# The B and C rows of a selective scan spread to all partitions by DMA from DRAM instead of by matmuls

**Trace summary.** How to read it: one execution, slowest core, us unless ns; L and a number is a source line. 1 busy time by engine, 2 the same in 40 slices (tenths; PEclk the granted TensorE clock), 3 DMA queues, 4 the chain that set the end, 5 groups by cost and what they waited for, 6 DMA issues and landing times. The chain is left out here.

```text
span 1394.7 us, 12398 instructions
## 1 busy us (share of the span) xinstructions
PE 1186.6 (85%) x3800; PEld 510.2 (37%) x3800; DVE 1127.3 (81%) x1295; ACT 839.8 (60%) x1071; POOL 583.9 (42%) x454
## 2 busy tenths in 40 slices
PE   6768888888677899988799687799888999998998
PEld 3423333332333344433343232233323333345543
DVE  7877888885999999999566679999956999995311
ACT  1148888888798888986025786566665566642100
POOL 0266666654000000000000287998856899892000
PEclk9959999999888999999799898999978999998899
DMA  6000000000000000020000000100001002010000
GB/s 263 1 1 1 2 1 2 2 2 1 16 16 30 16 27 0 0 75 1 17 0 1 0 8 8 38 16 8 8 8 38 8 14 99 8 54 19 8 23 30
DMA packets 26256, 30.35 MB, mean 22 GB/s; under 512 B 7792, under 2 KB 16240, under 8 KB 25936
## 3 DMA queue, kind: packets, MB, share of 16 engines
q1 hardware_dynamic: 26192, 29.57, 6.4%
HBM read 27.33 MB, written 2.10 MB: 21 GB/s over the span
## 5 line engine op out<-in xcount | busy, mean ns | idle before, releaser
L1098 POOL TENSOR_TENSOR arena<-arena 128x1024 f32<-128x1024 f32 x128 | 301.3, 2365 | 82.3 <-DVE arena L869 64.0
L869 DVE TENSOR_TENSOR_SCAN arena<-psum,arena 128x1024 f32<-128x1024 f32 x128 | 290.6, 2279 | 5.8 <-issue 3.5
L1700 PE MATMUL psum<-arena 128*128 128x512 f32 x512 | 264.6, 630 | 14.4 <-POOL arena L1098 14.0
L1186 ACT ACTIVATE arena<-arena 128x1024 f32<-128x1024 f32 (+2 forms) x210 | 223.9, 1106 | 50.1 <-DVE arena L702 37.3
L1354 ACT ACTIVATE psum<-arena 128x512 f32<-128x512 f32 (+1 forms) x256 | 166.1, 682 | 119.3 <-DVE arena L869 118.1
L702 DVE SCALAR_TENSOR_TENSOR arena<-arena 128x1024 f32<-128x1024 f32 (+2 forms) x182 | 207.1, 1189 | 0.0
L633 DVE TENSOR_REDUCE arena<-psum 128x1 f32<-128x512 f32 x256 | 169.8, 685 | 41.5 <-PE psum L1472 39.1
L1586 PE MATMUL psum<-arena 128*128 128x512 f32 (+1 forms) x352 | 166.2, 634 | 15.9 <-ACT arena L1221 15.9
L993 POOL TENSOR_TENSOR arena<-arena 128x4 f32<-128x4 f32 x8 | 8.9, 1114 | 376.5 <-DVE arena L526 376.5
L1700 PEld LDWEIGHTS psum<-arena 128*128 128x128 f32 x512 | 99.8, 201 | 147.1 <-issue 103.5
L1137 ACT ACTIVATE arena<-psum 128x1024 f32<-128x1024 f32 x128 | 126.1, 1021 | 39.1 <-PE psum L1490 39.0
(11 more groups left out here) (163 smaller groups left out, 1601.0 us busy)
## 6 DMA issues: line engine op xcount, KB each, us to landing
arena<-w SPq DMA_DIRECT2D x20, 256.0 KB, 3.0
arena<-w_in SPq DMA_DIRECT2D x16, 256.0 KB, 2.8
arena<-w_out SPq DMA_DIRECT2D x4, 1024.0 KB, 5.7
arena<-w SPq DMA_DIRECT2D x1, 2752.0 KB, 18.2
arena<-x SPq DMA_DIRECT2D x2, 1024.0 KB, 8.9
arena<-arena SPq DMA_DIRECT2D x128, 1.0 KB, 1.7
arena<-w_in SPq DMA_DIRECT2D x1, 2048.0 KB, 8.2
arena<-lora_b SPq DMA_DIRECT2D x1, 2048.0 KB, 10.9
```

Source lines behind the costliest of these rows:

```text
L869: V.tensor_tensor_scan(HF_[:, q % HN, :], bank(2 + 2 * (q % 2), 2), db.rearrange("p n t -> p (n t)"), 0.0, ALU.mult, ALU.add).then_inc(sca ...
L1098: G_.tensor_tensor(G[q % GN], HF_[:, q % HN, :], CR[:, 2 * p:2 * p + 2, :].rearrange("p n t -> p (n t)"), ALU.mult)\
L1186: A.activation(like(MARK[:, t % NMARK], unit), src, ACT.Sign, scale=float(SIGNS[i][0]), bias=const("edge_bias", src.shape[0])[:, i:i + 1]) ...
L1700: mm = T.matmul(bank(YS), ident, G[q % GN][:, h * S:h * S + S], start=False, stop=(p == PER - 1 and h == 1))
```

**Old kernel.**

| what | value |
|---|---|
| median of 3 runs | 1395.0 us |
| profiled execution: its own time, its span | 1396.57 us, 1394.7 us |
| granted TensorE clock, mean | 0.928 |
| PE busy | 1186.6 us (85%) |
| DVE busy | 1127.3 us (81%) |
| ACT busy | 839.8 us (60%) |
| POOL busy | 583.9 us (42%) |
| 64 row matmuls (L1649) | 759.2 to 1060.5 us |
| 128 scan instructions (L869), 2.28 us each | 789.9 to 1255.3 us |

**Reference program.**

```python
proj = hidden_states @ W_in.T
u, gate = jnp.split(proj, 2, axis=-1)
u = silu(conv(u) + conv_b)                      # causal, 4 taps
dt, Bm, Cm = jnp.split(u @ Wx.T, [32, 48], axis=-1)
dt, Bm, Cm = _rmsnorm(dt, dt_ln_w), _rmsnorm(Bm, b_ln_w), _rmsnorm(Cm, c_ln_w)
delta = softplus(dt @ Wdt.T + dt_bias)
def step(state, xs):
    d_t, B_t, C_t, u_t = xs
    dA = jnp.exp(d_t[..., None] * A)
    state = dA * state + (d_t * u_t)[..., None] * B_t[:, None, :]
    return state, jnp.einsum('bdn,bn->bd', state, C_t)
y = scan(step) + u * D_param
return (y * silu(gate)) @ W_out.T
```

**Modification.** The rows of a batch are written from `PN` to a DRAM tensor, and 16 DMAs a batch read them back, one for a pair of rows, each of 4 KB, broadcast to 128 partitions (512 KB written). The matmuls, copies and splits go. For batch 1 the engine that issues the DMAs waits, pair by pair, until the old pair has been read. The waits of the multiplications by B and C go from the copies to the DMAs.

```diff
+        ROWS = nc.dram_tensor("rows", (NB, 2, NS, S), F32, kind="Internal").ap()
...
+            def spread(buf, p, b, x, done):
+
+                rows = ROWS[b, x, 2 * p:2 * p + 2, :].rearrange("n t -> (n t)").unsqueeze(0)
+                sp.dma_start(buf[:, 2 * p:2 * p + 2, :].rearrange("p n t -> p (n t)"), rows.broadcast_to([P, 2 * S])).then_inc(done[p], 16)
+
+            def put_rows(b):
+
+                sp.wait_ge(pn_done, b + 1)
+                for x, a in enumerate((RK, 64)):
+                    sp.dma_start(ROWS[b, x], PN[b][a:a + NS]).then_inc(st_rows, 16)
+                sp.wait_ge(st_rows, 32 * (b + 1))
+
+            def next_rows(p):
+
+                q = BQ_ - PER + p
+                if q in BY_POOL:
+                    sp.wait_ge(dbp_done, BY_POOL.index(q) + 1)
+                else:
+                    sp.wait_ge(dbu_done, RANK[q] + 1)
+                spread(BR, p, 1, 0, ld_b)
+                sp.wait_ge(g_done, q + 1)
+                spread(CR, p, 1, 1, ld_c)
+
             for k in range(NK):
+                if k == 2:
+                    put_rows(0)
+                    for p in range(PER):
+                        spread(BR, p, 0, 0, ld_b)
+                        if p:
+                            spread(CR, p - 1, 0, 1, ld_c)
+                    spread(CR, PER - 1, 0, 1, ld_c)
+                if k == DC + 1:
+                    for p in range(PER - 2):
+                        next_rows(p)
                 if k >= 2:
                     sp.wait_ge(g_ps, k - 1)
                 c = k % DC
                 sp.dma_start(WG[:, k % 2], wi[:, :, DI + c * P:DI + c * P + P]).then_inc(ld_wg[k % 2], 16)
+                if k == DC + 1:
+                    for p in range(PER - 2, PER):
+                        next_rows(p)
                 if k == 4:
-                    sp.wait_ge(cs_done, NB)
+                    put_rows(1)
...
                 if k % DC == 0:
-                    dve.wait_ge(row_ev, ROW["B", k // DC, 2 * p + 1] + 1)
+                    dve.wait_ge(ld_b[p], 16 * (k // DC + 1))
...
                 if k % DC == 0:
-                    pool.wait_ge(row_ev, ROW["C", k // DC, 2 * p + 1] + 1)
+                    pool.wait_ge(ld_c[p], 16 * (k // DC + 1))
                 pool.wait_ge(scan_done, q + 1)
                 if q >= GN:
                     pool.wait_ge(ysum, q - GN + 1)
+                if q == 0:
+                    pool.wait_ge(u_done, NK)
```

More of the change, by code:

```diff
@@ L111 @@
 GATE_U = (9, 10, 11, 13)
[L112 to L134, removed]
 WO_GROUPS = [(0, (0, 1, 2, 3)), (0, (4, 5, 6, 7)), (1, (0, 1, 2, 3)), (1, (4, 5))]
@@ L201, in constants @@
     put("mean", mean)
[L202 to L205, removed]
     freq = (1.0 / 10000.0 ** (np.arange(0, HD, 2, dtype=np.float32) / np.float32(HD))).astype(np.float32)
@@ L315, in build @@
         WO = at(42024, 4 * E).rearrange("p (c n) -> p c n", c=4)
-        SS, SQ, RMS, RES2 = (at(42024 + S * k, S, SP_) for k in range(4))
-        WB = at16(42024 + S, 2 * S, SP_).rearrange("p (k t) -> p k t", k=2)
+        SS, SQ, RMS = (at(42024 + S * k, S, SP_) for k in range(3))
+        ROWS = nc.dram_tensor("rows", (NB, 2, NS, S), F32, kind="Internal").ap()
         DU = at(44072, 2 * S).rearrange("p (k t) -> p k t", k=2)
         PN = [at(45096, S, SP_), at(45096 + S, S, SP_)]
-        BS = at16(46120, S, SP_)
         AC = at(46376, P)
@@ L331, in build @@
         WD = at(51297, DI, RK)
-        CS = at16(52833, S, SP_)
-        PICK = at16(small + 144, NS * P, SP_).rearrange("p (n m) -> p n m", n=NS)
         MISC, YS, DT = 1, 6, 7
@@ L377, in build @@
                              "ms_ps", "rr_done", "pn_done"))
-        pick_done, cs_done, bs_done, row_ps, row_ev, zero_done = (
-            sem(n) for n in ("pick_done", "cs_done", "bs_done", "row_ps", "row_ev", "zero_done"))
-        hi_done, res_done, mid_done, diag_done = (sem(n) for n in ("hi_done", "res_done", "mid_done", "diag_done"))
+        zero_done, diag_done, st_rows = (sem(n) for n in ("zero_done", "diag_done", "st_rows"))
+        ld_b, ld_c = ([sem("ld_%s%d" % (x, p)) for p in range(PER)] for x in "bc")
         dt_ps, sp_done, mx_done, d_done, du_done, dup_done = (
@@ L820, in scaled_rows @@
                 V.scalar_tensor_tensor(PN[b], SS, LW[:, 0:1], RMS, ALU.mult, ALU.mult).then_inc(pn_done, 1)
[L822 to L832, removed]
             def delta(k):
@@ L884, in add_scan @@
                 V.tensor_tensor(X[:, i, :], X[:, i, :], ps, ALU.add).then_inc(x_scan, 1)
[L886 to L890, removed]
             clear(3)
@@ L895, in _ @@
                     scaled_rows(0)
-                for part in {DC + 2: (0,), DC + 3: (1, 2), DC + 4: (3,)}.get(j, ()):
-                    split(0, part)
+                    clear(5)
                 if j == NK - 2:
@@ L900, in _ @@
             times_b(0)
-            dve.wait_ge(row_ev, FRONT)
-            clear(5)
             for q in range(NQ):
@@ L916, in _ @@
                     scaled_rows(1)
-                if 13 <= q < 21 and q % 2:
-                    split(1, (q - 13) // 2)
             statistics(3, 0)
@@ L1080, in pool_times_b @@
                 if k % DC == 0:
-                    pool.wait_ge(row_ev, ROW["B", k // DC, 2 * p + 1] + 1)
+                    pool.wait_ge(ld_b[p], 16 * (k // DC + 1))
                 pool.wait_ge(du_done, k + 1)
@@ L1268, in squares @@
                     act.wait_ge(pn_done, b)
-                    act.wait_ge(cs_done, b)
-                    act.wait_ge(bs_done, b)
                 A.activation(SQ, bank((5, YS)[b])[0:SP_], ACT.Square).then_inc(sq_done, 1)
@@ L1279, in root @@
                 A.activation(RMS, RMS, ACT.Exp, scale=-0.5).then_inc(rr_done, 1)
[L1281 to L1311, removed]
             def silu_gate(k):
@@ L1361, in _ @@
                     root(0)
-                for i in ROW_J.get(j, ()):
-                    row(i)
                 silu_u(j)
-                for part in {DC + 1: (0,), DC + 2: (1, 2), DC + 3: (3,)}.get(j, ()):
-                    split(0, part)
                 if j == NK - 3:
@@ L1375, in _ @@
                         decay(0, h)
-            for i in range(ROW_J[NK - 1][-1] + 1, FRONT):
-                row(i)
             A.preload_act_table_set("natural_log_exp_and_others")
-            act.wait_ge(row_ev, FRONT)
             act.wait_ge(zero_done, 2)
@@ L1384, in _ @@
                     decay(q, h)
-                for u in (2 * q - 4, 2 * q - 3):
-                    for i in ROW_AT.get(u, ()):
-                        row(i)
                 if q == 1:
                     squares(1)
-                if 12 <= q < 20 and q % 2 == 0:
-                    split(1, (q - 12) // 2)
                 if q == 11:
@@ L1632, in mean_square @@
                 T.matmul(bank((DT, MISC)[b])[0:SP_], const("mean", SP_), SQ, start=True, stop=True).then_inc(ms_ps, 1)
[L1634 to L1650, removed]
             def delta_in(k):
@@ L1670, in _ @@
                 to_u(j, 0)
-                for i in ROW_J.get(j, ())[0:2]:
-                    row(i)
                 to_u(j, 1)
@@ L1677, in _ @@
                     mean_square(0)
-                for i in ROW_J.get(j, ())[2:]:
-                    row(i)
                 if j == DC + 3:
                     delta_in(0)
-            for i in range(ROW_J[NK - 1][-1] + 1, FRONT):
-                row(i)
             pe.wait_ge(conv_done, NK - 1)
@@ L1731, in out_group @@
                         pe.wait_ge(rr_done, NB)
-                    elif g == 1 and t == 0:
-                        pe.wait_ge(row_ev, len(ROWS))
                     else:
@@ L1750, in _ @@
                     if u == 20:
-                        pe.wait_ge(row_ev, 2 * NS)
+                        pe.wait_ge(conv_done, NK)
                         mean_square(1)
-                    for i in ROW_AT.get(u, ()):
-                        row(i)
                     for g, t, c in WO_AT.get(u, ()):
```

**Outcome.** Change in run time: -3.2%.

The kernel after the change took 1348.88 us, the median of 4 runs (1347.03 to 1352.41), against 1394.43 us before on the same chip. The ratio is 0.9676 with a 95% interval from 0.9653 to 0.9699: faster by 3.2%, about 46 us. The profiled execution took 1350.23 us, its span is 1348.4 us, and its mean granted TensorE clock 0.939 against 0.928 before.

The account below looks back on a forecast made before the run. VectorE was taken to set the pace in the scan stage, busy 58.31 us of 60. Savings of 10 to 11, 6 and 15 us, about 32 us in sum, gave 1363 us, with 1350 to 1382 us as the range.

Parts of the forecast that it names:

- The change of batches: Scan stage, 1020 to 1070 us: VectorE idles 16.5 us while copies and row matmuls wait for each other; 15 us back.
- The fall of the clock: At the switch from batch 0 to batch 1: the clock falls to 0.80, named beside the waits, without its own size.
- The first scan tiles: Start of the scans: late C rows and four split pieces of 0.68 us on VectorE, with their waits, cost 6 us.
- late C rows that hold GpSimd up: First scan tiles: GpSimd is delayed by C rows arriving late; part of the 6 us counted there.
- The end of the convolution: Tiles 11 to 15: without row matmuls waiting for ScalarE's copies, the first scan starts some 10 to 11 us earlier.
- The loads are off the path: Added broadcast loads, 8 MB a batch: at most 46 us for a batch, just fitting before the last pair is wanted.
- The strongest rival: Broadcast loads: 4 KB reads run at half rate, each batch's last pair some 35 us late, about 1430 us; slower 0.09.

**Why the prediction was right in direction and too small.**

The prediction was 1363 us with 1350 to 1382 us as its range; 1348.88 us were measured, 46 us below the kernel before where 32 were forecast, and just under the range. The main cause is the hand-over between TensorE and ScalarE. A row was spread by a matmul into a free PSUM bank (two of them in the convolution, one in the scans), and the next matmul into that bank waited until ScalarE had copied the row out. TensorE carries out its program in order, so the sums over states and the copies of the scan's input stood behind that wait, and VectorE waited for those. With the 64 matmuls and 64 copies put back into the changed kernel it took 1384.5 us; with the same work and no waits between the two engines, 1353.4 us. So the waits cost 31 us by the medians and the work about 4.5 us; the splits of batch 1 are the second part, with 11.7 us. In the profiled executions, up to the last scan, it was 24 us for the waits and 10.7 for the work; behind the scans, where the edit does not act, the execution without the waits had a higher granted TensorE clock (0.97 against 0.91, where 1 is 2.4 GHz) and was 5.3 us shorter. The Trainium skill, "PSUM — Partial Sum Buffer", section "Engine vs sequencer instructions", says that matmuls start and complete in program order; the trace agrees, with a row matmul that began after a wait of 3.79 us and the next sum over states 0.36 us behind it, not ahead of it.

- **The change of batches, forecast at 15 us, gave 25.9 us.** This is the step that failed most: the reason was right and the term mis-sized. It was read from one window of 50 us (1020 to 1070 us), in which VectorE idled 16.5 us. But the loss ran over tiles 7 to 9 of the 16 scan tiles: they took 105.5 us before and 79.6 us after, with VectorE busy 78 us in both. The row matmuls stood in tiles 7 and 8; in tile 9 TensorE waited 2.8 us for a load of `W_out`, issued late because TensorE was late, and VectorE 5.2 us behind it. The tiles at the edges of the window gained 5.6 and 5.3 us, the one in it 15.0. The reason given was copies and matmuls that wait for each other: without the waits the three tiles took 80.6 us, with them 100.4, so 19.8 of the 25.9 us are the waits and 1.0 the work. The other 5.1 us were in the kernel before alone, where the granted clock in tile 8 was 0.76 against 0.91; what made them no run separates. The fall of the clock, which the forecast named beside the waits, followed from them: without the waits the granted clock was 1.00 in all three tiles, with them 0.91 to 0.95, and after a wait of 3.79 us it was 0.53 and TensorE's pairs of matmuls took 1.91 us in place of 1.02. How much of the loss is the lower clock and how much the waiting itself, no run separates.
- **The first scan tiles, forecast at 6 us, gave 13.5 us.** This term was mis-sized too. Each row is split into three bf16 parts, and the four subtractions that this takes for batch 1 were priced at 0.68 us each, the time of one that began just ahead of GpSimd's instruction. Two of the four took 2.35 us, while GpSimd multiplied by C; the trace of the kernel before shows it as well, at 860.40 and 869.67 us. With these splits alone put back, tiles 1 and 2 took 64.2 us, against 55.2 without them and 64.5 before: 9 us for what looked like 2.7. The other 4.2 us were tile 0. The reason forecast for it, late C rows that hold GpSimd up, was not it: with the C rows there in time, by DMA, and the matmuls and copies put back the tile still took 31.3 us, and 26.9 without their waits.
- **The end of the convolution, forecast at 10 to 11 us, gave 8.0 us.** The forecast had four tiles shrink from 28.8 to about 18 us once TensorE no longer stood behind row matmuls that wait for copies. They did, to 18.4 us, and most of that was the waits: with matmuls and copies put back the four tiles took 28.75 us, without the waits 21.5. What failed is the step from there to the first scan, which was to come earlier by as much. The way from the last of these tiles to the first scan did not stay as it was: 6.0 us before, 8.4 after. In TensorE's program the copy of the scan's input stands behind the projection of tile 14, and ScalarE finished that tile late, behind a softplus and decays; VectorE waited 2.94 us for that copy. With the matmuls and copies but no waits this way took 12.0 us, so only 1.3 us of what the tiles gained by the missing waits reached the first scan.
- **The loads are off the path, as forecast.** The strongest rival, reads of the same 4 KB at half the rate of an ordinary load, did not come about: 16 loads of 512 KB ran at 405 to 423 GB/s over most of their time and had all landed 24 us after the first was issued, where 46 us were allowed, and before the first scan at 783 us. Over the change of batches VectorE waited for none. The delay given for that rival, 35 us a batch, is some 40 by its own figures: 16 loads at 5.7 us from 754 us on end at 845, and 805 was wanted.
- **The parts add up.** The matmuls and copies with their waits cost 35.7 us over the kernel after, the splits of batch 1 11.7 us; together 47.4, and 45.6 were measured. Making the change for batch 1 alone took the kernel to 1362.3 us, 33 us below the one before; in its trace the change of batches gained 24.4 us and tiles 1 and 2 9.1 us.

**What to carry to other kernels.**

When an engine that works in order has a small instruction with a hand-over to another engine in its program, price what stands behind the instruction, not the instruction: 64 matmuls and copies cost 4.5 us without their waits (10.7 us up to the last scan) and 36 with them. Size such a loss by whole periods of the loop (here tile by tile, over every tile in which the hand-over occurs), not by one window around the worst place. Where DMA queues lie idle and the data is wanted tens of microseconds later, spreading rows through DRAM takes the work out of the programs of all compute engines at once.

**What the runs showed of the hardware that was not expected.**

A subtraction of VectorE on 16 partitions with both operands in SBUF took 0.68 us or 2.35 us. It took 2.35 us where a multiplication of GpSimd of 2.34 us had begun 0.53 us before it; in two other places the subtraction began 0.04 and 0.05 us ahead and kept its 0.68 us, and GpSimd's multiplication took 2.84 and 2.85 us in place of 2.35. The multiplication by B on VectorE, with one operand in PSUM, kept its 1.2 us beside GpSimd throughout. The Trainium skill, "SBUF — State Buffer", section "Who interferes with whom", says that a VectorE instruction with two SBUF inputs and a GpSimd instruction that reads SBUF exclude each other, and that the first to issue holds the other up; the trace agrees, with those numbers.

Reads of one 4 KB piece of DRAM into all 128 partitions ran at 405 to 423 GB/s, no slower than the loads from distinct rows at the start of the kernel before, which ran at 371 to 440 GB/s over most of 3 to 25 us.
